# Negative maxima as rows of the turned queries, and another order of rotation in local attention

**Profile.** One profiled execution on the slowest core, in us unless ns is written; L12 is line 12 of the kernel. 1 busy time (PEld: TensorE's weight loads), 2 busy tenths in 40 slices (PEclk: granted clock), 3 DMA queues, 4 the chain that ended last, 5 costly groups with the idle time before them and its releaser, 6 DMA issues. The chain is left out here.

```text
span 3897.5 us, 100282 instructions
## 1 busy us (share of the span) xinstructions
PE 3238.9 (83%) x35677; PEld 2045.0 (52%) x35677; DVE 2833.2 (73%) x7053; ACT 1966.8 (50%) x4030; POOL 1704.7 (44%) x1604
## 2 busy tenths in 40 slices
PE   6588888888778399898968888888696888888878
PEld 5445555554555155555535556555463555555544
DVE  6777777775443588888858888888466888888767
ACT  4446666665434166666644555555233555555422
POOL 1233333332645433333326566656124665665434
PEclk9889999999689599999989999999898999999989
DMA  2210000000122100000001110010111101000011
GB/s 81 83 56 6 5 5 5 5 4 1 49 69 80 38 8 7 5 7 7 3 17 24 24 25 22 22 27 20 32 30 28 23 22 27 22 22 22 19 38 49
DMA packets 171478, 101.23 MB, mean 26 GB/s; under 512 B 81306, under 2 KB 154572, under 8 KB 171340
## 3 DMA queue, kind: packets, MB, share of 16 engines
q1 hardware_dynamic: 167244, 91.02, 9.1%
q0 software_dynamic: 4096, 8.40, 0.8%
HBM read 34.23 MB, written 20.45 MB: 14 GB/s over the span
## 5 line engine op out<-in xcount | busy, mean ns | idle before, releaser
L2281 POOL TENSOR_TENSOR win_swapped<-win_raw,win_w_sin 128x512 f32<-128x512 f32 x256 | 380.0, 1505 | 466.2 <-ACT win_raw L2201 466.2
L917 DVE TENSOR_REDUCE mha_neg_top<-mha_ps_s 128x2 f32<-128x512 f32 x512 | 340.9, 687 | 82.9 <-PE mha_ps_s L520 81.8
L2002 PE MATMUL win_bank<-win_w_w_qkv,win_h_t 128*128 128x512 f32 x768 | 395.5, 638 | 3.4 <-ACT win_h_t L2194 2.0
L733 ACT ACTIVATE gqa_probs<-gqa_ps_st 128x384 f32<-128x384 f32 x512 | 249.2, 494 | 221.2 <-PE gqa_ps_st L535 218.5
L2293 POOL TENSOR_TENSOR win_turned<-win_turned,win_swapped 128x1024 f32<-128x1024 f32 x128 | 349.4, 2729 | 23.8 <-issue 16.7
L733 ACT ACTIVATE mha_probs<-mha_ps_st 128x512 f32<-128x512 f32 x512 | 290.9, 602 | 128.0 <-PE mha_ps_st L526 127.7
L2326 DVE TENSOR_TENSOR win_scaled<-win_turned,win_inv_norm 128x1024 f32<-128x1024 f32 x128 | 287.1, 2243 | 24.9 <-issue 24.5
L914 DVE TENSOR_REDUCE gqa_neg_top<-gqa_ps_s 128x1 f32<-128x128 f32 x512 | 146.4, 286 | 137.3 <-PE gqa_ps_s L531 136.0
L2201 ACT COPY win_raw<-win_bank 128x512 f32<-128x512 f32 x256 | 149.4, 585 | 190.2 <-PE win_bank L2002 177.2
L2272 DVE TENSOR_TENSOR win_turned<-win_raw,win_w_cos 128x1024 f32<-128x1024 f32 x64 | 198.3, 3098 | 36.5 <-ACT win_raw L2201 26.6
L915 DVE TENSOR_REDUCE gqa_neg_top<-gqa_ps_s 128x1 f32<-128x256 f32 x512 | 211.9, 414 | 0.0
(11 more groups left out here) (352 smaller groups left out, 9572.4 us busy)
## 6 DMA issues: line engine op xcount, KB each, us to landing
win_v_ext<-win_v_ext SPq DMA_DIRECT2D x64, 260.0 KB, 3.4
win_v_ext<-win_v_ext SPq DMA_DIRECT2D x64, 130.0 KB, 3.3
moe_rows_in<-in_const_zeros SPq DMA_DIRECT2D x20, 256.0 KB
moe_xs<-moe_rows_in SPq DMA_DIRECT2D x20, 256.0 KB
moe_rows_out<-moe_y SPq DMA_DIRECT2D x20, 256.0 KB
sha_x_in<-in_x SPq DMA_DIRECT2D x32, 128.0 KB, 2.1
net_x_res<-in_x SPq DMA_DIRECT2D x32, 128.0 KB, 2.2
gqa_x_in<-net_x_res SPq DMA_DIRECT2D x32, 128.0 KB, 2.0
```

The costliest lines, as they stand in the source:

```text
L733: act.activation(probs[:, (u ^ 1) % 8, 0:n_cols], ps_st[u % 2][:, 0:n_cols], ACT.Exp, scale=scale)\
L917: last = dve.tensor_reduce(neg_top[:, :, h:h + 1], ps_s[h % 2][:, :].rearrange("p (t c) -> p t c", t=TILES), AX_X, ALU.max, negate=True)
L2002: pe.matmul(bank[t][:, :], h_t[:, t * P:(t + 1) * P], w_qkv[:, c, :], start=True, stop=True).then_inc(sem[done], 1)
L2281: pool.tensor_tensor(b[:, :, :, a:a + LD // 2], x[:, :, :, other:other + LD // 2], sin[c][:, :, a:a + LD // 2].unsqueeze(2).broadcast_to(h ...
```

**Timings so far.**

- median time of 3 runs: 3898.13 us (3893.54 to 3900.64)
- the profiled execution's own time; its span: 3899.32 us; 3897.5 us
- busy share of the span: PE, DVE, ACT, POOL: 83%, 73%, 50%, 44%
- DVE busy in 500 to 600 us (`gqa`), 1500 to 1600 us (`mha`), 2300 to 2400 us (`win`): 74.42, 83.58, 81.95 us
- PE busy in the same three stretches: 90.24, 89.76, 88.53 us
- one step of local attention (residual at 2298.60 us, the next at 2321.36 us): 22.76 us
- starts of consecutive 256-column bf16 matmuls in `mha` (for example 1602.31, 1602.42): 0.11 us apart
- SyncE, loading `mha_x_in`: issue of one transfer in the timeline: 0.48 us
- `gqa_x_in<-net_x_res`, 128 KB, issue to landing (median): 2.0 us
- `win_v_ext<-win_v_ext`, 260 KB, on-chip move, issue to landing (median): 3.4 us

**Computes.**

```python
# grouped (16 query heads, 4 key heads, causal in blocks of 128) and many-head (16 heads, 256 tokens)
scores = einsum('bthd,bshd->bhts', q, k) / sqrt(8)
attn = softmax(scores, axis=-1)
out = einsum('bhts,bshd->bthd', attn, v)
# local attention, two layers, 8 heads of 64, windows of 64 tokens
q = l2norm(q) * qs;  k = l2norm(k) * ksc
q = q * cos * scale + rotate_half(q) * sin * scale
k = k * cos / scale + rotate_half(k) * sin / scale
o = softmax(banded(q * 8 @ k.T)) @ v
```

**Change tried.** In the many-head stages the rows 48 and 49 of the turned keys hold ones. SyncE moves the turned negative maxima (high and low) into rows 48 and 49 of the turned queries, with four transfers a sequence (two halves, high and low), and the second scores add them in the same matmul; the picking matmuls are gone. LAG goes from 2 to 4, the weighing of values, the turning of outputs, the output projection and the turning of rows move to later heads, and VectorE's copy of the values is parted from that of queries and keys. In local attention VectorE does the cosine product of the queries too, GpSimd begins its sine products after both cosine products, and the inverse norms are worked out in the next step, behind the split of the maxima.

```diff
-LAG = 2
+LAG = 4
+TOP_ROWS = slice(48, 50)
...
+            def move_tops(s):
+                sp.wait_ge(sem["mt_copied"], s.n + 1)
+                for c in range(2):
+                    for low in range(2):
+                        at, row = ROWS * c + low * HEADS // 2, ROWS * c + TOP_ROWS.start + low
+                        sp.dma_start(q_t[s.slot][row:row + 1, :, :], m_t[s.slot][at:at + HEADS // 2, :])\
+                          .then_inc(m_moved[s.slot], 16)
...
                     load(s)
+                    move_tops(s - 3)
...
-                    pe.matmul(out_t[:, 0:S], pick, m, start=True, stop=False)
+                    pe.matmul(out_t[:, 0:S], ka[:, 0:P], qa, start=True, stop=not gated)
...
-                    pe.matmul(late, pick, m[:, from_q], start=False, stop=False)
-                    pe.matmul(out_t[:, 0:S], ka[:, 0:P], qa, start=False, stop=False)
-                    last_t = pe.matmul(late, ka[:, P:S], qa[:, from_q], start=False, stop=not gated)
+                    last_t = pe.matmul(late, ka[:, P:S], qa[:, from_q], start=not gated, stop=not gated)
...
                         if u == 0:
-                            pe.wait_ge(sem["mt_copied"], a.n + 1)
+                            pe.wait_ge(m_moved[a.slot], a.turn * 64 + 64)
...
-                    if finish and h == 2:
-                        weigh_values(s - 2, 3)
-                    if attend and h in (7, 11, 15):
+                    if finish and h in (1, 5):
+                        weigh_values(s - 2, 2 + h // 4)
+                    if attend and h in (9, 13):
...
-                        if h == 4:
+                        if h == 7:
                             turn_outputs(s - 2, do_front)
...
-                    take_qkv(s)
+                    take_qk(s)
+                if slot == 6:
+                    take_v(s)
...
+            dve.memset(k_rows[:, :, TOP_ROWS], 1.0)
...
             def rotate(s, c):                                  # GpSimd, local attention
                 pool.wait_ge(sem["qk"[c] + "_raw"], s.n * 2 + 2)
+                if c == 0:
+                    pool.wait_ge(sem["k_cos_ready"], s.n + 1)
                 times_sin(c)
-                if c == 0:
-                    wait_count(pool, sem["q_ready"], s.n)
-                    times_cos(pool, 0)
                 pool.drain()
-                if c == 1:
-                    pool.wait_ge(sem["k_cos_ready"], s.n + 1)
...
                 if do_scores:                                  # VectorE, local attention
+                    norms(s)
                     scale(s, 0)
                     scale(s, 1)
                 if front:
-                    turn_k(s + 1)
+                    turn(s + 1, 0)
+                    turn(s + 1, 1)
...
                 if do_scores:
                     maximum(s, 0)
-                if front:
-                    norms(s + 1)
```

More of the change, by code:

```diff
@@ L406, in many_head_attention @@
         front_bf = [f[:, :].bitcast(BF16) for f in front]
-        names = ("xt_done xt_copied x_ms_ready x_rms_ready qkv_done qkv_taken squared head_rms_ready "
+        names = ("xt_done xt_copied x_ms_ready x_rms_ready qkv_done qkv_taken v_taken squared head_rms_ready "
                  "q_high_ready k_high_ready q_rest_ready k_rest_ready q_mid_ready k_mid_ready q_low_ready k_low_ready "
@@ L414, in many_head_attention @@
         x_loaded = [room.sem(f"x_loaded{r}") for r in range(3)]
+        m_moved = [room.sem(f"m_moved{r}") for r in range(3)]
         next_weights = Ahead(room, ahead)
@@ L461, in _ @@
                 load(Step(0, n))
+                move_tops(Step(0, n - 3))
+            for n in range(n_seq - 3, n_seq):
+                move_tops(Step(0, n))
             next_weights.wait(sp)
@@ L509, in both_scores @@
                     qa, ka, out_t = q_t[a.slot][half, ht // 2, :], k_t[a.slot][half, kgroup(ht), :], ps_st[u % 2]
-                    pick, m = consts["pick"][half, ht // 2, :], m_t[a.slot][half, :]
                     late, from_q = (out_t[:, S:3 * P], slice(P, S)) if gated else (out_t[:, S:2 * S], slice(0, S))
@@ L556, in turn_outputs @@
                 if has_front:
-                    pe.wait_ge(sem["qkv_taken"], s.n + 4)
+                    pe.wait_ge(sem["v_taken"], s.n + 4)
                 else:
@@ L590, in begin @@
                     project_qkv(s)
-                if slot == 11:
+                if slot == 12:
                     if after_finish:
@@ L597, in begin @@
                     turn_rows(s, 1, q_rows)
-                if slot == 12:
+                if slot == 13:
                     turn_rows(s, 0, k_rows)
-                if slot == 13:
+                if slot == 14:
                     turn_rows(s, 1, k_rows)
@@ L624, in step @@
                             turn_m(s - 1)
-                    if finish and h == 2:
-                        weigh_values(s - 2, 3)
-                    if attend and h in (7, 11, 15):
-                        if h == 7 and finish:
+                    if finish and h in (1, 5):
+                        weigh_values(s - 2, 2 + h // 4)
+                    if attend and h in (9, 13):
+                        if h == 9 and finish:
                             pe.wait_ge(sem["ot_copied"], (s - 1).n)
-                        weigh_values(s - 1, (h - 7) // 4)
+                        weigh_values(s - 1, (h - 9) // 4)
                     if finish:
-                        if h == 4:
+                        if h == 7:
                             turn_outputs(s - 2, do_front)
-                        if h == (5 if gated else 6):
+                        if h == (8 if gated else 9):
                             turn_attn(s - 2)
-                        if h == 6 and gated:
+                        if h == 9 and gated:
                             gate_logits(s - 2)
-                        if h == 9:
+                        if h == 11:
                             project_out(s - 2)
@@ L735, in step @@
                     if finish:
-                        if h == 2:
+                        if h == 5:
                             take_outputs(s - 2)
-                        if h == (5 if gated else 6):
+                        if h == (8 if gated else 9):
                             take_attn(s - 2)
-                        if h == 6 and gated:
+                        if h == 9 and gated:
                             gate_tanh(s - 2)
@@ L828, in _, with take_qk @@
             cos, sin = consts["cos"], consts["sin"]
-            def take_qkv(s):
+            def take_qk(s):
                 if gated:
@@ L835, in take_qkv, with take_v @@
                     dve.wait_ge(sem["qkv_done"], s.n * 2 + (t + 1))
-                    if t == 0 and not (isinstance(s.n, int) and s.n < 3):
-                        dve.wait_ge(sem["pv_done"], (s - 2).n * QUADS)
                     made = qk[:, t * NQK:(t + 1) * NQK, :].rearrange("p h d -> p (h d)")
+                    if gated:
+                        last = dve.scalar_tensor_tensor(made, front[t][:, 0:NQK * HD], x_rms[:, t:t + 1],
+                                                        w["b_qkv"][:, 0:NQK * HD], ALU.mult, ALU.add)
+                    else:
+                        last = dve.tensor_copy(made, front[t][:, 0:NQK * HD])
+                last.then_inc(sem["qkv_taken"], 1)
+            def take_v(s):
+                if not (isinstance(s.n, int) and s.n < 3):
+                    dve.wait_ge(sem["pv_done"], (s - 2).n * QUADS)
+                for t in range(TILES):
                     v_made = v_ext[s.slot][:, t, :, 0:HD]
@@ L841, in take_qkv @@
                     if gated:
-                        dve.scalar_tensor_tensor(made, front[t][:, 0:NQK * HD], x_rms[:, t:t + 1],
-                                                 w["b_qkv"][:, 0:NQK * HD], ALU.mult, ALU.add)
                         last = dve.scalar_tensor_tensor(
@@ L847, in take_qkv @@
                     else:
-                        dve.tensor_copy(made, front[t][:, 0:NQK * HD])
                         last = dve.tensor_copy(v_made, v_from)
-                last.then_inc(sem["qkv_taken"], 1)
+                last.then_inc(sem["v_taken"], 1)
             def norm_heads(s, part):
@@ L896, in begin @@
                     copy_mid(s, k_rows, rest_k, (1, 5), "k")
-                if slot == 13:
+                if slot == 14:
                     take_keys(s, 0)
-                if slot == 14:
                     take_keys(s, 1)
@@ L971, in step @@
                     if finish:
-                        if h == 4:
+                        if h == 7:
                             normalise(s - 2)
-                        if h == 7 and gated:
+                        if h == 10 and gated:
                             gate(s - 2)
-                        if h == 9:
+                        if h == 11:
                             residual(s - 2)
-                        if h == 11 and not gated:
+                        if h == 12 and not gated:
```

(10 more changed lines are left out.)

**After the run.** The kernel now needs 1.3% less time.

The kernel after takes 3850.14 us (median of 4 runs, 3844.79 to 3852.25) against 3896.93 us before: the ratio is 0.9874, 95% interval 0.986 to 0.9889. It is 47 us faster. The forecast was 3708 us.

What follows compares the result with a forecast made beforehand. It took TensorE and VectorE waiting for each other to bound the many-head stages, and nearly gapless VectorE (soon TensorE) local attention. 3898 - 50 (many-head) - 140 (local attention) gave about 3708 us, range 3625 to 3795.

Steps and rivals of the forecast that it cites:

- Local attention, forecast at 140 us: Local attention: GpSimd starting after both cosine products speeds VectorE, saving 2.2 us a step over 64 steps, 140 us.
- 1.25 each had been said: Local attention, VectorE: both scalings and both cosine products take about 1.25 us each, 5.0 us in place of 7.7.
- nearly gapless: Local attention: VectorE has almost no idle time over a 22.76 us step.
- it binds, as was said: Local attention: TensorE, 88% busy before, soon becomes the limit.
- Freed TensorE time: Many-head stages: dropped picking matmuls free 3.4 us (ungated) and 2.6 us (gated) a sequence; half shows, about 45 us a stage.
- The wait for the moved rows: Many-head stages: the four SyncE transfers end about a microsecond after head 4 could start; some 0.6 us a sequence stays exposed.
- the rows would land 3.9 us after the copy of the maxima: Many-head stages: copy ends at 1619.30 us, last transfer lands near 1623.2, at 0.48 us an issue and 2.0 to landing.
- the net of 50 us saved in the many-head stages: Many-head stages: freed TensorE time less the exposed moves saves 25 us in each of the two stages.
- The slower case: Moves land 3 us late for TensorE and VectorE gains nothing from GpSimd's delay: about 3960 us; chance of slower 0.05.

**Why the prediction was wrong.**

The main cause of the measured outcome: local attention gained 158 us and the many-head stages lost 110 us, so that 47 us were left. The loss comes from the new places of the work in the many-head stages, and half of it is TensorE at half clock in the gated stage. There TensorE stood still 2 us a sequence for VectorE's copy of the values, and its granted clock fell to 0.50 for microseconds behind it (0.89 on average in the stage, 1.00 before). With 30 useless matmuls put into that wait and nothing else changed, the clock was 1.00 again and the kernel took 3796 us in place of 3850 us.

Point by point:

- Local attention, forecast at 140 us, was right in mechanism and nearly in size. With the many-head stages put back and only this part of the change kept, the kernel took 3739.7 us, 158 us below before. VectorE's two scalings took 1.23 us each once GpSimd waited, the two cosine products 2.54 us together (1.25 each had been said), the cast of the maxima 0.18 us in place of 1.18. The step of one sequence went from 22.76 to 20.37 us, and TensorE is now busy 96% of it, so that it binds, as was said. VectorE had been called nearly gapless; it was busy 19.23 of those 22.76 us before and 14.54 of 20.37 after, so of the 4.7 us that it saved 2.4 show. The Trainium skill, GPSIMD Engine Reference, section 8 (Key points), says that GpSimd shares its SBUF interfaces with VectorE, with contention for VectorE instructions with two SBUF inputs or in a 2-port perf mode. The scaling has two such inputs, and its 3.35 us beside GpSimd and 1.23 us without it agree. The cast has one and was slowed as well; whether it ran in such a mode no run here shows.
- Freed TensorE time was to give 45 us in each many-head stage. The step was right in sign and two times too large: with the picking matmuls left out and the old order kept, the kernel got 46 us faster in both stages together (3739.7 to 3693.8 us).
- The wait for the moved rows was put at 0.6 us a sequence, some 40 us. It was smaller in the new order: without the transfers and their wait the kernel took 3835.0 us, 15 us less than after. That the rows would land 3.9 us after the copy of the maxima came true (607.55 to 611.42 us), but by two errors that cancel: the four issues took 2.67 us in place of 1.92, and the last row was there 1.2 us behind them in place of 2.0.
- The step that failed is the one that was not there: the prediction took the net of 50 us saved in the many-head stages from the matmuls and the moves alone, and gave the new places of all other work (four heads behind, outputs turned at head 7, values copied at slot 6) no price. The runs put it at 141 us, the difference between the kernel with the new order and no moves (3835.0 us) and the one with the old order, the same matmuls and no moves (3693.8 us). So the account of the many-head stages is 46 us gained by the matmuls, 141 us lost by the new order and 15 us by the moves: 110 us lost.
- Of the 141 us, the half clock in the gated stage is the largest piece that was found: the useless matmuls gave back 54 us, and the wait itself stayed (1.92 us a sequence for useful work). With the matmuls left out and the old order kept the clock there was 0.97, so most of the fall to 0.89 came with the new order and not with the smaller number of matmuls.
- With the copy of the values one slot earlier and nothing else changed the kernel got 51 us faster, half in each many-head stage. In the gated stage that undoes part of the new order's cost: the wait for the values (58 us in all) was 0.4 us in the old order. In the ungated stage it does not: TensorE waited for that copy 24 us in the old order and 20 us in the new one. This gain and that of the useless matmuls act on the same wait in the gated stage and are not to be added; no run had both.
- The new order was still needed for the moves: with the moved rows and the old order the kernel took 3908 us, since the rows land about 4 us after the maxima are copied and TensorE then waited 2 to 3 us a sequence. The order hides that wait and brings others.
- The slower case was put at 3960 us. Its own terms, 3 us of wait in each of 64 sequences against 90 us of freed TensorE time, make about 4000 us; it did not come about.

What stays open is the rest of the 141 us. With the useless matmuls the gated stage takes 772.0 us, 48 us above the old order without the picking matmuls (723.5 us). The wait for the values that stays in that kernel, 1.92 us in a sequence or, by estimate, 61 us over 32 of them, is long enough for it; but where the copy came earlier and this wait was gone, a new one of 1.5 us appeared behind VectorE's normalising, and the clock was 0.95. Moving a group of the weighing to another head (6 us) and the head norms to earlier slots (8 us) found little. In the ungated stage 22 us are left with the values copied earlier (653.3 us, and 631.6 in the old order). There TensorE waits 39 us for VectorE's copy of the turned keys, 27 us more than in the old order, which is enough for it. No run moved that copy, so this is argued, not shown.

**What to carry to other kernels.**

When work is taken off an engine and the rest is moved to make room, price the moved places too: for each wait, ask which instruction of the other engine's queue now stands in front of the one waited for. Here a copy of 0.4 us, put behind two parts of the norms and a maximum, left TensorE idle 2 us a sequence, and the half clock behind that wait cost 54 us, more than the 46 us that the removed matmuls were worth. If TensorE stands idle in bursts, read the granted clock microsecond by microsecond; a run with useless matmuls in the gap tells whether the clock behind it is part of the price, since the gap itself stays.

**What the runs showed of the hardware.**

- TensorE with less to do became slower: granted clock 1.00 before and 0.89 after in the same stage, with 5150 matmuls in 500 us before and 3990 after. With the matmuls taken out and the old places of all work kept it was 0.97 (4555 matmuls), so idle time in bursts went with most of the fall. It fell to 0.50 (1.2 GHz) behind an idle 2.01 us that itself followed another idle 1.10 us. A 256-column bf16 matmul record then took 0.39 us in place of 0.28, and eight f32 transposes 1.94 us in place of 1.04. The Trainium skill, TensorE: Matmul & The Clock Gate, Part 1 (What's actually happening), says that "the default state is throttled, and activity releases the throttle"; the run with the useless matmuls agrees, with 1.00 where 0.89 had been.
- Thirty useless matmuls a sequence in an idle gap of 2 us made the kernel 54 us faster (3850 to 3796 us).
- Four transfers of 4 KB from one on-chip tile into another, issued by SyncE one behind the other, took 2.67 us to issue, and the matmul that waited for the last of them started 3.84 us after the first issue began (607.58 to 611.42 us). A 128 KB load took 2.0 us from issue to landing.
- A VectorE cast of 16 columns took 0.93 us on average in the kernel before, where GpSimd's multiplications ran beside it, and 0.18 us without them, five times less; a scaling of 1024 columns went from 3.35 to 1.23 us.
